# One expert feed-forward layer: routed rows gathered and added in memory, in two tables, in place of rows scattered out and fetched back

### Which function is being tuned?

```python
x = layernorm(x + attention(x))                      # (8192, 256) rows
probs = softmax(x @ gate_w.T)                        # 8 experts
topk_w, topk_i = top_k(probs, 2)
topk_w = topk_w / sum(topk_w)
combine = sum(one_hot(topk_i, 8) * topk_w, axis=1)   # (8192, 8)
eo[e] = (silu(x @ w_gate[e]) * (x @ w_up[e])) @ w_down[e]     # 256 -> 352 -> 256
out = sum_e combine[:, e] * eo[e]
so = silu(x @ sw_gate) * (x @ sw_up) @ sw_down
x = layernorm(x + out + sigmoid(x @ shared_gate_w.T) * so)
```

### What was edited?

The rows are no longer sorted into rows_in and fetched from rows_out. For each routed unit the kernel works out the list of its tokens (one matmul and four VectorE instructions), GpSimd gathers those rows straight from x1_rows, where each row now also carries its 8 expert weights, and ScalarE multiplies the unit's result by the row's weight. GpSimd then adds the result rows to a table in memory with an accumulating indirect transfer: even units to sums_rows, which starts as the row itself plus the shared expert for the first half and as the row for the second half, odd units to odd_rows, which starts as zeros. An add waits for the add two units before it. In SUM the kernel loads sums_rows and adds odd_rows to it with two accumulating transfers a unit; the results of the shared expert go through four banks in turn. The router's steps are spread over the first 14 steps of SEND, and all loops of the expert part are unrolled.

```diff
--- before.py
+++ after.py
...
-                for j in range(n, blanks, HEADS):
-                    sp.dma_start(blank[j * P:(j + 1) * P, :], zeros[:, :]).then_inc(blanked, 16)
+                if n < len(blanks):
+                    sp.dma_start(blanks[n], zeros[:, 0:blanks[n].shape[1]]).then_inc(blanked, 16)
...
+        y_banks = (ps_y, ps_l, ps_o, ps_t2)
+
+        def y_bank(u):
+            return y_banks[(u - LAST) % 4] if phase(u) == SUM else ps_y
 
...
+            def load_unit(u):
+
+                if u >= U2:
+                    sp.wait_ge(y_ev, u - U2 + 1)
+                sp.dma_start(u_in[:, u % U2, 0:D], tile_of(x1_rows, token_tile(u))).then_inc(u_ld[u % U2], 16)
+
+            def copy_tile(t):
+                sp.dma_start(tile_of(sums_rows, t), tile_of(x1_rows, t)).then_inc(copied, 16)
+
+            def store_weights():
+                sp.wait_ge(rt, R_COMB)
+                sp.dma_start(x1_rows[0:T, D:DW].rearrange("(t p) e -> p t e", p=P), comb[:, :, :]).then_inc(comb_st, 16)
+
+            def store_shared(u):
+                sp.wait_ge(y_ev, u + 1)
+                sp.dma_start(tile_of(sums_rows, u), u_out[:, u % U, :]).then_inc(y_st[u % U], 16)
+
+            def load_sums(q):
+                if q == 0:
+
+                    for k in range(U):
+                        sp.wait_ge(added[k], 16 * (ROUTED // U))
+                if q >= SR:
+                    sp.wait_ge(f_norm, 2 * (q - SR) + 2)
                 for h in range(2):
+                    sp.dma_start(s_in[:, q % SR, h, :], tile_of(sums_rows, q + h * HALF)).then_inc(s_ld[q % SR], 16)
...
+            for u in range(UNITS + 11):
+                if phase(u) in (SEND, SUM):
+                    load_unit(u)
+                if phase(u) == SEND:
+                    copy_tile(HALF + u)
+                if u == 12:
+                    store_weights()
+                if phase(u - 4) == SEND:
+                    store_shared(u - 4)
+                if phase(u - 5) == SUM:
+                    load_sums(u - 5 - LAST)
+                if phase(u - 10) == SUM:
+                    store_sums(u - 10 - LAST)
+            sp.wait_ge(comb_st, 16)
...
-            def send(u, k, i):
-                pool.wait_ge(send_ld[k], 2 * 16 * (i + 1))
-                hold(pool, passed, slot_done, 2 * u + 1)
-                for h in range(2):
-                    for c in range(TOPK):
-                        nc.gpsimd.indirect_dma_start(
-                            out=rows_in, out_offset=bass.IndirectOffsetOnAxis(ap=to[:, k, c, h, :], axis=0),
-                            in_=x_send[:, k, h, :], in_offset=None).then_inc(sent[k], 16)
-            def fetch(q, k):
-                if not (isinstance(q, int) and q < U):
-                    hold(pool, passed, f_step, F_STEPS * (q - U) + F_SUMS)
-                hold(pool, passed, slot_done, 2 * (HALF + q) + 1)
-                for h in range(2):
-                    for c in range(TOPK):
-                        nc.gpsimd.indirect_dma_start(
-                            out=y_in[:, k, h, c, :], out_offset=None, in_=rows_out,
-                            in_offset=bass.IndirectOffsetOnAxis(ap=to[:, k, c, h, :], axis=0)).then_inc(got[k], 16)
...
+            def gather(u):
+                pool.wait_ge(token_done, u - HALF + 1)
+                pool.wait_ge(y_ev, u - U2 + 1)
+                nc.gpsimd.indirect_dma_start(
+                    out=u_in[:, u % U2, :], out_offset=None, in_=x1_rows,
+                    in_offset=bass.IndirectOffsetOnAxis(ap=token[:, u % NT_RING, :], axis=0)).then_inc(gathered[u % U2], 16)
+
+            def add_rows(u):
+                pool.wait_ge(y_ev, u + 1)
+
+                if u > HALF + 1:
+                    pool.wait_ge(added[(u - 2) % U], 16 * (turn_of(u - 2, U) + 1))
+                nc.gpsimd.indirect_dma_start(
+                    out=(sums_rows, odd_rows)[u % 2], out_offset=bass.IndirectOffsetOnAxis(ap=token[:, u % NT_RING, :], axis=0),
+                    in_=u_out[:, u % U, :], in_offset=None, compute_op=ALU.add).then_inc(added[u % U], 16)
+
+            pool.wait_ge(comb_st, 16)
+            for u in range(HALF, LAST + 6):
+                if u - 6 == HALF:
+
+                    pool.wait_ge(copied, 16 * HALF)
+                    for k in range(U):
+                        pool.wait_ge(y_st[k], 16 * (HALF // U) + 16)
+                if phase(u - 6) == EXPERTS:
+                    add_rows(u - 6)
+                if phase(u) == EXPERTS:
+                    gather(u)
 
...
+            def add_odd(q):
+                pool.wait_ge(s_ld[q % SR], S_ALL * (q // SR + 1))
+                for h in range(2):
+                    nc.gpsimd.dma_start(s_in[:, q % SR, h, :], tile_of(odd_rows, q + h * HALF), accum_op=ALU.add
+                                        ).then_inc(summed[q % SR], 16)
+
+            for q in range(4):
+                add_odd(q)
+            for q in range(HALF):
+                if q + 4 < HALF:
+                    add_odd(q + 4)
+                inverse(q, q % SR)
 
...
+            def take_weight(u):
+                e = act.value_load(unit_tab[0:1, u - HALF:u - HALF + 1], min_val=0, max_val=NE - 1)
+                act.wait_ge(gathered[u % U2], 16 * (turn_of(u, U2) + 1))
+                nc.scalar.activation(w_row[:, u % U, :], u_in[:, u % U2, bass.ds(e + D, 1)], ACT.Copy
+                                     ).then_inc(w_done, 1)
...
+                act.wait_ge(w_done, u - HALF + 1)
+                nc.scalar.activation(u_out[:, u % U, :], ps_y[:, 0:D], ACT.Identity, scale=w_row[:, u % U, :]
+                                     ).then_inc(y_ev, 1)
...
-            def add_experts(q, k, i):
-                dve.wait_ge(got[k], 2 * TOPK * 16 * (i + 1))
-                dve.wait_ge(s_ld[k], 16 * (i + 1))
-                dve.wait_ge(y_ev, q + LAST + 1)
-                for c in range(TOPK):
-                    for h in range(2):
-                        if c:
-                            dve.wait_ge(f_step, F_STEPS * q + 1 + h)
-                        old = s_in[:, k, :] if (c, h) == (0, 0) else sums[:, k, h, :]
-                        V.scalar_tensor_tensor(sums[:, k, h, :], y_in[:, k, h, c, :], wsl[:, k, c, h, :], old,
-                                               ALU.mult, ALU.add).then_inc(f_step, 1)
...
+            def mark_tiles(u):
+                j = u - HALF
+                if j >= 2:
+                    dve.wait_ge(count_done, j - 1)
+                V.tensor_scalar(reached[:, j % 2, :], lane[:, :], tile_from[:, j:j + 1], None, ALU.is_ge
+                                ).then_inc(mark_done, 1)
+            def count_inside(u):
+                j = u - HALF
+                dve.wait_ge(count_done, j + 1)
+                V.tensor_scalar(before_it[:, :], cnt_banks[j % 2][:, 0:P], slot_no[:, j:j + 1], 0.0,
+                                ALU.is_le, ALU.add, accum_out=inside[:, u % U2, :]).then_inc(inside_done, 1)
+            def past_the_last(u):
+                dve.wait_ge(inside_done, u - HALF + 1)
+                V.tensor_scalar(beyond[:, u % U2, :], inside[:, u % U2, :], float(P), spare_row[:, :],
+                                ALU.is_ge, ALU.mult).then_inc(beyond_done, 1)
+            def name_tokens(u):
+                j = u - HALF
+                dve.wait_ge(beyond_done, j + 1)
+                if u - NT_RING >= HALF:
+                    dve.wait_ge(added[u % U], 16 * (turn_of(u - NT_RING, U) + 1))
+                V.scalar_tensor_tensor(token[:, u % NT_RING, :], inside[:, u % U2, :], cnt_banks[j % 2][:, P:P + 1],
+                                       beyond[:, u % U2, :], ALU.add, ALU.add).then_inc(token_done, 1)
...
+                    dve.wait_ge(summed[q % SR], S_ALL * (q // SR + 1))
+                    into, old = s_in[:, q % SR, 1, :], s_in[:, q % SR, 1, :]
...
+            for u in range(UNITS + 8):
+                if phase(u - 3) == SEND:
+                    shared_result(u - 3)
+                if phase(u - 5) == SUM:
+                    shared_result(u - 5)
+                if phase(u + 5) == EXPERTS:
+                    count_inside(u + 5)
+                if phase(u - 7) == SUM:
+                    mean_shift(u - 7 - LAST)
+                if phase(u - 2) is not None:
+                    hidden_low(u - 2)
+                if phase(u + 5) == EXPERTS:
+                    past_the_last(u + 5)
+                if phase(u - 1) is not None:
+                    hidden(u - 1)
+                if phase(u + 5) == EXPERTS:
+                    name_tokens(u + 5)
+                if phase(u) is not None:
+                    unit_low(u)
+                if phase(u + 7) == EXPERTS:
+                    mark_tiles(u + 7)
+                if phase(u - 6) == SUM:
+                    statistics2(u - 6 - LAST)
+                router_step(u)
...
+                if phase(u) != SUM or u == LAST:
+                    wait(pe, y_ev, u)
+                elif u < LAST + 4:
```

(285 more changed lines are left out.)

335 lines of the change are left out of this document (109 added, 226 removed).

### What does the profiler show before the change?

The page is one execution under the profiler, slowest core; times in us unless marked ns, Lnnn a source line. Parts: engine busy times, 40 slices in busy tenths (PEclk is TensorE's granted clock), DMA queues, the critical chain, the costliest instruction groups (busy, mean ns, idle before and its releaser), DMA issues. The chain is left out here.

```text
span 2609.1 us, 61776 instructions
## 1 busy us (share of the span) xinstructions
PE 2395.1 (92%) x19410; PEld 1486.2 (57%) x19411; DVE 1901.5 (73%) x2970; ACT 1621.8 (62%) x3313; POOL 656.4 (25%) x896
## 2 busy tenths in 40 slices
PE   7999999999999999999999977668699999997775
PEld 4444444443443443444443356567699999997665
DVE  7889989989889889889889938853334444444776
ACT  3788878878878878878888856322244444443333
POOL 1312213103212212212110025257500000002776
PEclk8999999999999999999999989888899999999887
DMA  4445545545545445545445348546422222223554
GB/s 106 101 86 96 103 79 97 103 78 98 101 80 100 98 79 101 100 77 101 83 93 91 72 151 275 161 146 208 150 71 69 72 70 71 72 72 97 156 165 134
DMA packets 210462, 277.99 MB, mean 107 GB/s; under 512 B 45816, under 2 KB 175192, under 8 KB 210272
## 3 DMA queue, kind: packets, MB, share of 16 engines
q1 hardware_dynamic: 197984, 241.94, 40.7%
q0 software_dynamic: 12288, 33.57, 4.0%
HBM read 91.79 MB, written 81.79 MB: 67 GB/s over the span
## 5 line engine op out<-in xcount | busy, mean ns | idle before, releaser
L472 DVE TENSOR_REDUCE rmax<-ps_rows 128x1 f32<-128x1024 f32 x1024 | 1245.7, 1225 | 150.2 <-PE ps_rows L540 128.2
L429 ACT ACTIVATE probs<-ps_cols 128x512 f32<-128x512 f32 x2048 | 1113.5, 597 | 165.9 <-PE ps_cols L554 89.5
L540 PE MATMUL ps_rows<-k_r,q_r 64*128 64x512 f32 x2048 | 753.0, 448 | 4.9 <-DVE rmax L472 3.2
L554 PE MATMUL ps_cols<-q_r,k_r 64*128 64x512 f32 x2048 | 754.1, 447 | 0.0
L565 PE MATMUL ps_o<-probs,v_st 128*32 128x256 f32 x8192 | 655.0, 391 | 0.0
L554 PEld LDWEIGHTS ps_cols<-q_r,k_r 64*128 64x128 f32 x2048 | 305.5, 185 | 403.1 <-ACT probs L429 300.5
L565 PEld LDWEIGHTS ps_o<-probs,v_st 128*32 128x32 f32 x8192 | 161.3, 108 | 380.0 <-ACT probs L429 265.2
L340 POOL TENSOR_TENSOR mparts<-rmax,zeros 128x8 fp32r<-128x8 f32 x128 | 26.2, 205 | 1165.1 <-DVE rmax L472 1165.1
L540 PEld LDWEIGHTS ps_rows<-k_r,q_r 64*128 64x128 f32 x2048 | 305.4, 187 | 20.8 <-DVE rmax L472 17.8
L1059 POOL DMA_INDIRECT ff_y_in<-rows_out,ff_to x128 | 128.2, 1001 | 559.5 <-issue 559.2
L1338 DVE TENSOR_TENSOR ff_hT_lo<-ff_ps_h,ff_hT_hi 128x384 fp32r<-128x384 f32 x200 | 111.3, 556 | 175.9 <-ACT ff_hT_hi L1140 175.7
(11 more groups left out here) (185 smaller groups left out, 3354.3 us busy)
## 6 DMA issues: line engine op xcount, KB each, us to landing
q_r<-parts SPq DMA_DIRECT2D x768, 64.0 KB, 2.3
k_r<-parts SPq DMA_DIRECT2D x768, 64.0 KB, 2.4
rows_in<-zeros SPq DMA_DIRECT2D x136, 128.0 KB, 2.1
ff_u_in<-rows_in SPq DMA_DIRECT2D x136, 128.0 KB, 2.0
rows_out<-ff_sums SPq DMA_DIRECT2D x136, 128.0 KB, 1.9
ctx_d<-ctx_sb SPq DMA_DIRECT2D x8, 1024.0 KB, 4.9
ff_c_in<-ctx_d SPq DMA_DIRECT2D x64, 128.0 KB, 3.0
ff_x_in<-in_x SPq DMA_DIRECT2D x64, 128.0 KB, 2.9
```

The source lines that it names most:

```text
L429: nc.scalar.activation(probs[:, g % PROBS, j * MM_N:(j + 1) * MM_N], ps_cols[i % BANKS][:, :], ACT.Exp, scale=SCALE).then_inc(exp_done, 1)
L472: nc.vector.tensor_reduce(rmax[:, n % 2, qt:qt + 1], ps_rows[i % 2][:, :], AX.X, ALU.max).then_inc(rows_free, 1)
L540: mm = pe.matmul(ps_rows[i % 2][:, j * MM_N:(j + 1) * MM_N], q_r[HIGH_ROWS:HIGH_ROWS + KP, n % RING, qt * P:(qt + 1) * P], k_r[HIGH_ROWS:H ...
L554: pe.matmul(ps_cols[i % BANKS][:, :], k_r[0:KP, n % RING, kt * P:(kt + 1) * P], q_r[0:KP, n % RING, j * MM_N:(j + 1) * MM_N], start=True, ...
```

### How long did it take before?

| | before |
|---|---|
| time, median of 3 runs | 2608.01 us (2607.95 to 2609.07) |
| the profiled execution | 2610.86 us |
| its span in the trace | 2609.1 us |
| TensorE busy | 2395.1 us (92%) |
| VectorE busy | 1901.5 us (73%) |
| ScalarE busy | 1621.8 us (62%) |
| GpSimd busy | 656.4 us (25%) |
| mean granted TensorE clock | 0.961 |

### Did it help?

Run time went down by 4.9%.

The changed kernel takes 2481.85 us (median of 4 runs, 2477.98 to 2482.2), against 2608.32 us for the kernel before beside it. The ratio is 0.9511, 95% interval 0.9495 to 0.9528.

A forecast was written before the change was run, and what follows sets the result against it. The prediction took GpSimd's indirect transfers to bound the first and last stages and TensorE the routed units. Loop start 1695, first units 125, routed units 507 and last stage 158 sum to 2485 us, range 2445 to 2575.

The forecast's parts named there:

- The mechanism: GpSimd's indirect transfers, moved under the 136 routed units, take 2.5 to 3.1 us a unit, below TensorE's 3.63 us.
- start of the loop: Ahead of the expert loop: without the 19.6 us gap of TensorE, the loop starts near 1695 us.
- routed units: The 136 units of the middle stage, paced by TensorE at 3.73 us each, take about 507 us.
- last stage: Final sums of 32 units and the end: 128 us, 15 us late start and 15 us drain, in all 158 us.
- first 32 units: Shared expert's first stage falls to TensorE's pace, about 117 us, plus some 8 us of router delay: 125 us.
- the strongest way to be slower: Routed units: at 10 us an add, waiting two units back, units come every 5 us, total about 2660 us; slower has 0.13.
- limit of 7 us: Routed units: if an add takes 7 us or less from issue to landing, its chain hides under TensorE's pace.
- one stand of TensorE of 19.6 us: Ahead of the shared expert's first unit TensorE stands still while VectorE routes; the change removes this 19.6 us.
- The drain of 14.5 us: After the first 32 units of the kernel before, a 14.5 us drain that the change removes.
- 0.1 us for the new matmul: Routed units: one more short matmul a unit on TensorE, estimated at 0.1 us.
- GpSimd's 4 us a unit: Final sums: two accumulating transfers, about 3.1 us, and two small instructions on GpSimd, taken as 4 us a unit, 128 us.

### Why the prediction held, and where its terms did not

The forecast was 2485 us (2445 to 2575), faster; measured were 2481.85 us. The mechanism is right. That the sum is so close is luck: three of its terms missed and largely cancelled (start of the loop -16.9 us, routed units -13.3 us, last stage +27.4 us).

- **Main cause: GpSimd's indirect transfers no longer pace two stages.** The prediction read from the kernel before that the scattering beside the first 32 units and the fetching beside the last 32 set their pace, and that under the 136 routed units there is room. This is shown. In the first stage of the old kernel 121 of GpSimd's 128 transfers started 0.3 us after GpSimd was done with the one ahead, waiting for nothing. With half of these transfers left out, the old kernel took 2518.09 us in place of 2610.71 us: the first stage went from 165.5 to some 121 us, the last from 227.5 to 181.3 us. In the changed kernel they take 122.9 and 185.4 us, 84.7 us of the 129.0 us gained.

- **The transfers hide only because two adds are in flight.** The prediction named the chain of accumulating adds as the strongest way to be slower, free of cost up to 7 us an add. An add lands 3.8 us after its start, and the next one that waits for it starts 0.8 us later. Two in flight are thus one in 2.3 us, under TensorE's 3.63 us a unit; one in flight is one in 4.6 us, over it. With each add waiting for the one just before it, the kernel took 2630.29 us, 0.7% slower than the kernel before the change, and its routed units took 4.67 us each. Two adds in flight are what the gain stands on; the second table lets them go without touching the same rows. The limit of 7 us left the 0.8 us out: by these numbers it is 2 x 3.63 - 0.8 = 6.5 us.

- **Missed: the start of the loop.** The prediction had 1695 us; it is 1678.1 us. It counted one stand of TensorE of 19.6 us, but the router made TensorE stand twice. The first stand, ahead of that one, is in the waits of TensorE in the kernel before:

```profile
PE ff_ps_g L1451 <- DVE ff_router_chosen L1263: 17.0, 1, 17.0
```

  In the changed kernel TensorE waits there for 2.5 us, for the first unit's load. With the router's new steps put ahead of the first unit again, the loop started at 1699.9 us: of the 33.7 us by which it starts earlier than the old one, 21.8 us come from spreading the steps, and the other 11.9 us from the new steps being shorter than the old (23.3 us and not 37.6 us from TensorE's last matmul ahead of them to the first unit). The spreading costs the first 32 units 6.5 us, and that kernel took 2494.1 us, so it is worth 12 us in all.

- **Held: the first 32 units.** Predicted 125 us with 8 us of delay by the router's steps, measured 122.9 us; without these steps in it the stage takes 116.4 us, so they delay it by 6.5 us. The drain of 14.5 us behind these units is gone: TensorE has no wait at the first routed unit.

- **Missed: the routed units.** Predicted 136 x 3.73 = 507 us, measured 493.7 us (3.63 us each). The forecast added 0.1 us for the new matmul to a pace of 3.63 us, which came from dividing a window of some 134 units by 136. The old kernel in fact took 504.3 us, 3.71 us a unit, because TensorE stopped at every eighth unit, where its loop over 8 units starts over: 17 times for 0.7 us (11.6 us in its waits). The units between took 3.58 us, so the stops and the slow matmuls behind them cost some 17 us (504.3 - 136 x 3.58). The unrolled loop has none of these stops. The added matmul costs 0.07 us a unit: the last six routed units, beside which none is left, took 3.56 us.

- **Missed: the last stage.** Predicted 158 us with the end, measured 185.4 us. The prediction took GpSimd's 4 us a unit as its pace. The pace is a cycle, 5.35 us a unit (171.3 us for 32): a buffer is free when its pair is normalised, the load into it takes 3.4 us, the add to it stands in GpSimd's order ahead of the inverse deviation that an earlier pair needs for its own norm, and VectorE, which waits for that, holds up TensorE. With the two calls turned round, and no other change, the kernel took 2443.65 us and the last stage 145.7 us, which is under the 158 us.

### What carries over to other kernels?

Where a slow engine paces two short stages and is idle in a long one, move its work into the long one, and size the move by three numbers for each unit: its issue time, the pace of the stage, and the time from start to landing of any transfer that must wait for another. A transfer that reads and writes memory in place belongs in as many tables as it needs to have in flight: here one add in flight loses 0.7%, and two gain 4.9%. No run had two adds in flight on one table; by the reference a token goes to an expert only once, so units of one expert have no token in common, and one table might do except where the expert changes. That is argued and not measured. When buffers go round between several engines, look in each engine's order for a call that waits for a later item standing ahead of one that frees an earlier item; turning two such calls round gave another 38 us here.

### What did the runs show of the hardware?

- An indirect add of 128 rows keeps GpSimd for 1.59 us, an indirect gather of as many rows (32 bytes longer) for 0.99 us; they land 3.8 and 2.8 us after their start. The Trainium skill, Perfetto Trace Analysis, in "DMA Instruction — SWDGE (GPSIMD)", says that the profile's end of such an instruction is the end of writing descriptors, not of moving data. By that rule the row of GpSimd hides the flight, and the trace agrees: 1.59 us in the row, 3.8 us to the landing.
- From the landing of an add to the start of the next add that waited for it passed about 0.8 us (2101.84 to 2102.61 with one add in flight), against 0.30 us of idle time between two transfers that wait for nothing.
- Every run with these adds kept the wait of an add for the one before on the same table. The Trainium skill, DMA: Bandwidth & Descriptors, in "Rules for kernel authors", says that an accumulating transfer reads its destination and writes it later, that another write to the same bytes landing in between is lost, and that one has to wait for the earlier transfer's semaphore. No run here shows a lost add.
- Granted clock: in the last stage TensorE was granted 0.90 while it waited for the cycle (busy for 134 of 171 us), and 1.00 with the two calls turned round, when it was busy for 121 of 133 us.
